# One transfer each for x and its transpose instead of two halves each

## The chip, the cores and the metric

The kernel runs on all 8 cores of one Trainium2 chip, without any exchange between them: cores 0 to 3 take the first sequence of the batch, cores 4 to 7 the second, and each writes 256 of its 1024 tokens. A core has TensorE (PE; its weight loads are PEld), VectorE (DVE), ScalarE (ACT), GpSimd (POOL) and SyncE (SP), which here only issues DMA. The metric is the device time of the slowest core in microseconds (us).

## The reference

Four blocks one after the other on x of 2 x 1024 tokens with 256 channels, with a conditioning vector `cond` of 64 numbers per sequence. The change concerns the loads of the first block:

```python
def _L0_cond_ref(x, cond, norm_w, up_w, down_w):
    scale = cond @ norm_w.T + 1.0
    ms = jnp.mean(x * x, axis=-1, keepdims=True)
    h = x * (scale[:, None, :] * jax.lax.rsqrt(ms + EPS))
    u = h @ up_w.T
    val, gate = jnp.split(u, 2, axis=-1)
    h = val * jax.nn.gelu(gate, approximate=False)
    hq = h + jax.lax.stop_gradient(act_quant(h) - h)          # 8-bit rows
    wq = down_w + jax.lax.stop_gradient(weight_quant(down_w) - down_w)   # ternary
    return hq @ wq.T + x
```

The second block is an adapter whose two matrices are generated from `cond` by weights `Wdd` and `Wdu` of 8.4 MB each; the third is attention with 16 heads and a SwiGLU feed-forward part; the fourth a layer norm with a conditioned bias.

## The kernel before

Each core holds all 1024 tokens of its sequence, its own 256 first, and runs block one, block two and the keys and values for all of them, and the rest for its own. The tokens are 8 tiles of 128 (`t`, lines 1246 to 1275), or two chunks of 512 (`W`). x comes in twice: token-major as `X` (128 partitions x 8 tiles x 256 channels, 8 KB a partition), which block one needs for the mean squares and the residual, and transposed as `XTR` (channels on the partitions), which feeds the up matmuls.

All loads are issued by SyncE, in program order, on one queue (lines 312 to 364). At the start that order is: `cond1`, 64 KB of `smallSB`, the first half of `XTR`, two of the four pieces of the up weights (`RAW`), the first half of `X`, the other two pieces, the down weights (`downRaw`, 1 MB), the rest of `smallSB`, and then the generator weights `genT`, 16 pieces of 1 MB, into a ring of four slots (`RING`). From the fifth piece on an issue waits until TensorE has used the piece four before it (line 322). The second halves of `XTR` and `X` are issued after the third and the fourth piece (lines 341 to 344).

What the loads set going: `split_xt` (line 711) on VectorE scales a chunk of `XTR` by `scale` and splits it into a high part `HH` and a low part `HL`, chunk 0 at the start and chunk 1 in tile 2 (line 851). `up_halves` (line 548) on ScalarE makes `upH` of each up piece and VectorE the low part `upL` (line 723). `mean_squares` (line 470) on ScalarE sums the squares of four tiles of `X`, for chunk 0 between the second and the third up piece (line 571), for chunk 1 in tile 2. Each half of x and of xT has a semaphore of its own (`ld_x`, `ld_xt`).

TensorE runs, per tile, two halves of up (line 1005: for value and gate, three passes of two matmuls each, line 1019), between them a number of generator pieces that the table `GEN_AT` gives (line 53; `generate`, line 1028, matmuls at line 1038), the turning of the quantised rows (line 1050) and the down matmuls (line 1060). The first piece is used in tile 1, after `sum_down` and `condition_rows` (lines 1249 and 1250), which need the down weights and the rest of `smallSB`; the last three in tile 6. Then come the adapter, the projections (line 980 holds their matmuls) and attention.

Of the kernel before, what the change touches and what calls it, by code (L numbers as in the profile page):

```python
# [15 lines left out]
F32 = mybir.dt.float32  # L16
F32R = mybir.dt.float32r
BF16 = mybir.dt.bfloat16
ALU = mybir.AluOpType
# [4 lines left out]
B, S, D, FF, C = 2, 1024, 256, 1024, 64  # L24
P = 128
W = 512
KD = D // P
NT = S // P
NC = S // W
# [103 lines left out]
def build(nc, xT, x, condT, smallW, upT, downT, genT, bddT, wdT, wuT, bduT, bd, bu,  # L133
          qkvT, woT, ghT, outT, outb, rows3, out):
    ctx = ExitStack()
    with ctx:
        def sem(name):
            return ctx.enter_context(nc.semaphore(name))
# [4 lines left out]
        def at(name, shape, dt, off):  # L143
            return nc.alloc_sbuf_tensor_at(name, shape, dt, offset=base + off)


        X = at("X", [P, NT, D], F32, 0)
# [10 lines left out]
        VEC = at("VEC", [P, 10], F32, c0 + 7 * KB + 256)  # L158
# [11 lines left out]
        xh_r = hid_r + 16 * KB  # L170
# [8 lines left out]
        HID = at("HID", [P, 2, FF], F32, hid_r)  # L179
        QB = at("QB", [P, 2, FF], BF16, hid_r + 8 * KB)  # L180
        QTS = at("QTS", [P, 2, FT, P], BF16, hid_r + 12 * KB)
        XTR = at("XTR", [P, NC, KD, W], F32, xh_r)
        HH = [at(f"HH{c}", [P, KD, W], F32R, xh_r + 8 * KB * (c + 1)) for c in range(NC)]
        HL = [at(f"HL{c}", [P, KD, W], F32R, xh_r + 8 * KB * (c + 1) + 4 * KB) for c in range(NC)]
        upH = at("upH", [P, KD, 2 * FF], F32R, up_r)
# [20 lines left out]
        qkvL = at("qkvL", [P, KD, 3 * D], F32R, qkv_r + 6 * KB)  # L206

        width = [P * n for _, n in SUBS]

        def per_sub(name, rows, cols, dt, places):  # L210
# [12 lines left out]
        def sub_view(u, banks, k):  # L223
# [43 lines left out]

        ld_cond, ld_scale, ld_small, ld_rows, ld_w3 = (sem(n) for n in (
            "ld_cond", "ld_scale", "ld_small", "ld_rows", "ld_w3"))
        ld_x = [sem(f"ld_x{i}") for i in range(NC)]  # L270
        ld_xt = [sem(f"ld_xt{i}") for i in range(NC)]
        ld_up = [sem(f"ld_up{i}") for i in range(4)]
        ld_down, ld_qkv, ld_base, ld_wo, ld_oo = (sem(n) for n in ("ld_down", "ld_qkv", "ld_base", "ld_wo", "ld_oo"))
        ld_ring = [sem(f"ld_ring{i}") for i in range(RING)]
# [36 lines left out]

        @block.sync
        def _(sp):
            def load_xt(c):
                sp.dma_start(XTR[:, c, :, :], xT[:, :, c * W:(c + 1) * W]).then_inc(ld_xt[c], 16)

            def load_x(c):
                sp.dma_start(X[:, 4 * c:4 * c + 4, :], x[:, 4 * c:4 * c + 4, :]).then_inc(ld_x[c], 16)

            def load_gen(d):  # L320
                if d >= RING:
                    sp.wait_ge(gen_mm, d - RING + 1)
                sp.dma_start(ring[:, d % RING, :], genT[d, :, :]).then_inc(ld_ring[d % RING], 16)

            def load_base():
                sp.wait_ge(up_split, 4)
                for t_, s_ in ((baseD, wdT), (biasD, bddT), (baseU, wuT), (biasU, bduT)):
                    sp.dma_start(t_[:, :], s_).then_inc(ld_base, 16)

            sp.dma_start(cond1[:, :], condT).then_inc(ld_cond, 16)  # L330
            sp.dma_start(smallSB[:, 0:D], smallW[:, 0:D]).then_inc(ld_scale, 16)
            load_xt(0)
            for s in range(4):
                sp.dma_start(RAW[:, s, :, :], upT[:, :, UPCOL[s]:UPCOL[s] + W]).then_inc(ld_up[s], 16)
                if s == 1:
                    load_x(0)
            sp.dma_start(downRaw[:, :, :], downT).then_inc(ld_down, 16)
            sp.dma_start(smallSB[:, D:], smallW[:, D:]).then_inc(ld_small, 16)
            for d in range(2 * PIECES):
                load_gen(d)  # L340
                if d == 2:
                    load_xt(1)
                if d == 3:
                    load_x(1)
                if d == 6:
                    load_base()
                if d == 9:
                    for t_, s_ in ((buB, bu), (outbB, outb)):
                        sp.dma_start(t_[:, :], s_.partition_broadcast(P).rearrange("p a n -> p (a n)")).then_inc(ld_rows, 16)
                    sp.dma_start(bdv[:, :], bd).then_inc(ld_rows, 16)  # L350
            sp.dma_start(qkvRaw[:, :, :], qkvT).then_inc(ld_qkv, 16)
            for i in range(3):
                sp.dma_start(w3[:, i, :], rows3[i:i + 1, :].partition_broadcast(P)
                             .rearrange("p a n -> p (a n)")).then_inc(ld_w3, 16)

            sp.wait_ge(proj_mm, 7)
            sp.dma_start(woRaw[:, :, :], woT).then_inc(ld_wo, 16)
            for s in range(4):
                sp.dma_start(ghRaw[:, s, :, :], ghT[:, :, UPCOL[s]:UPCOL[s] + W]).then_inc(ld_gh[s], 16)
            sp.dma_start(ooRaw[:, :, :], outT).then_inc(ld_oo, 16)  # L360
            for i in range(OT):
                sp.wait_ge(y_made, i + 1)
                sp.dma_start(out[:, i, :], Y[:, i, :]).then_inc(y_out, 16)
            sp.wait_ge(y_out, 16 * OT)
# [103 lines left out]
        @block.scalar  # L468
        def _(act):
            def mean_squares(c):  # L470
                act.wait_ge(ld_x[c], 16)
                for t in range(4 * c, 4 * c + 4):
                    if t >= 2:
                        act.wait_ge(ms0_made, t - 1)
                    nc.scalar.activation(junk[:, t % 2, :], X[:, t, :], ACT.Square,  # L475
                                         accum_out=ms0[:, t:t + 1]).then_inc(ms0_made, 1)
# [92 lines left out]
            up_halves(0)  # L569
            up_halves(1)  # L570
            mean_squares(0)
            up_halves(2)
            up_halves(3)
# [60 lines left out]
            def units(us):  # L634
                for kind, p, _, _, _ in us:
                    if kind == "W":
                        act.wait_ge(s1_mm, unit[0] + 1)
                        nc.scalar.activation(OH[:, p, :], PS[:, unit_bank(unit[0]), 0:OWN], ACT.Copy).then_inc(oh_made, 1)
                    if kind == "T":
                        act.wait_ge(s1_mm, unit[0] + 1)  # L640
                        nc.scalar.activation(QS[:, p, :], PS[:, unit_bank(unit[0]), 0:OWN],
                                             ACT.Copy).then_inc(s1_read[unit_bank(unit[0])], 1)
                    unit[0] += 1
# [40 lines left out]
        def _(dve):  # L684
            count = [0]

            def link(ins):
                count[0] += 1
                ins.then_inc(dve_step, 1)
                dve.wait_ge(dve_step, count[0])  # L690
# [18 lines left out]
            dve.wait_ge(scale_ready, 1)  # L709

            def split_xt(c):
                dve.wait_ge(ld_xt[c], 16)
                for k in range(KD):
                    link(nc.vector.tensor_scalar(HH[c][:, k, :], XTR[:, c, k, :], VEC[:, k:k + 1], None, ALU.mult))
                    last = nc.vector.scalar_tensor_tensor(HL[c][:, k, :], XTR[:, c, k, :], VEC[:, k:k + 1],
                                                          HH[c][:, k, :], ALU.mult, ALU.subtract)
                last.then_inc(xt_split, 1)

            split_xt(0)
            for s in range(4):  # L720
                c = UPCOL[s]
# [79 lines left out]
            def turned(n):  # L801
                _, first, p, pairs, bank, _ = TURNS[n]
                dve.wait_ge(turn_mm, n + 1)
                tokens = slice(P * first, P * first + W // pairs)
                nc.vector.tensor_copy(KS[:, p:p + pairs, tokens],
                                      PS[:, bank, :].rearrange("p (a n) -> p a n", a=pairs)).then_inc(turn_read[1], 1)
# [126 lines left out]
            for i in range(OT):  # L933
                last = nc.vector.tensor_scalar(XN5[:, i, :], PS[:, X2_BANK, D * i:D * i + D], rs3[:, i:i + 1], None, ALU.mult)
# [525 lines left out]
```

## Time and profile before

| | us |
|---|---|
| median of 2 runs | 233.51 (233.4 to 233.63) |
| the profiled execution | 234.81 |
| its span, slowest core (core 0) | 232.9 |
| spans of the 8 cores | 224.4 to 232.9 |
| TensorE busy, core 0 | 204.7 (88% of the span) |
| VectorE, ScalarE, GpSimd busy, core 0 | 142.8, 107.0, 59.1 |
| DMA moved, core 0 | 28.42 MB, mean 122 GB/s |

The page gives one execution on the slowest core. Busy shares are means over stages with different limits: the DMA engines of core 0 are full in the first 40% of the span and nearly idle behind it. What bounds a stage is read from the chain of waits, which is followed back from the last instruction, and from windows of time. In the timeline, SPq marks DMA issues of SyncE; the time given there is that of the issue, and when the data has landed is given apart.

### The profile page before, as it was taken

The page shows a single profiled execution, that of the slowest core. Times are in us where ns is not written, and L with a number is a line of the kernel's source. Part 1 is how long each engine was busy: PE and PEld are TensorE (multiplying, and loading weights), DVE is VectorE, ACT ScalarE, POOL GpSimd, SP SyncE. Part 2 cuts the span into 40 slices and gives each one's busy share as a digit, 9 for nine tenths or more (in the row PEclk, how much of TensorE's full clock was granted, in tenths as well). Part 3 has the DMA queues.
Part 4 walks back from the last instruction along what each step waited for, and adds up shares of the span by engine and source line. Part 5 has one row for each costly group of instructions (what it writes and reads, how often), then busy time and mean ns, then how long its engine had stood idle before and what let it go on. Part 6 is the DMA issues. An engine that isn't in the chain of part 4 may idle for free.

```text
span 232.9 us, 3871 instructions; the slowest of 8 cores (224.4 to 232.9 us)
## 1 busy us (share of the span) xinstructions
PE 204.7 (88%) x1529; PEld 146.3 (63%) x1529; DVE 142.8 (61%) x265; ACT 107.0 (46%) x217; POOL 59.1 (25%) x60
## 2 busy tenths in 40 slices
PE   6744899999999996997599989999999998989991
PEld 6532576677666762785488657565556654569990
DVE  2622599247739381999746878676988831046654
ACT  2142622152221420356367657675868798622110
POOL 1002000002101121744251250049999300010003
PEclk9987598899999997999889999997999999999997
DMA  5999999888699996000000196000000000000001
GB/s 112 214 202 288 270 373 267 292 288 234 225 194 335 343 332 255 3 0 0 0 3 0 13 300 275 3 0 0 3 1 3 0 3 0 3 0 0 3 0 45
DMA packets 7937, 28.42 MB, mean 122 GB/s; under 512 B 1008, under 2 KB 2480, under 8 KB 5616
## 3 DMA queue, kind: packets, MB, share of 16 engines
q1 hardware_dynamic: 7920, 28.19, 40.7%
q8 instruction: 12, 0.20, 0.4%
q14 instruction: 5, 0.04, 0.1%
HBM read 27.92 MB, written 0.26 MB: 121 GB/s over the span
## 4 chain that ended last, share of the span: by engine, by line
PE 61%; DVE 15%; DMA 11%; ACT 7%; issue 2%; SPq 1%; POOL 1%; POOLq 0%; DVEq 0%
PE PS L1019 15%; PE PS L980 7%; DMA RAW<-in_upT 7%; PE PS L1184 7%; PE PS L1231 6%; PE PS L1038 5%; PE PS L1386 5%; DMA ring<-in_genT 4%; PE PS L1152 3%; DVE NM L906 3%; PE PS L1342 3%; ACT PT L659 3%; PE PS L1060 3%; DVE wuL L694 2%; DVE XN L779 1%
## 5 line engine op out<-in xcount | busy, mean ns | idle before, releaser
L906 DVE TENSOR_REDUCE NM<-PS 128x1 f32<-128x512 f32 (+1 forms) x64 | 41.4, 686 | 11.3 <-PE PS L1184 11.0
L659 ACT ACTIVATE PT<-PS 128x512 f32<-128x512 f32 x64 | 33.8, 616 | 5.3 <-PE PS L1342 5.1
L1019 PE MATMUL PS<-upH,HH 128*128 128x512 f32 x64 | 22.9, 441 | 9.0 <-ACT upH L551 8.2
L1184 PE MATMUL PS<-KS,QS 64*128 64x256 f32 (+1 forms) x96 | 24.5, 368 | 1.7 <-DVE NM L906 1.1
L559 ACT ACTIVATE HID<-PS,st 128x512 f32<-128x512 f32 x16 | 10.9, 685 | 31.8 <-PE PS L1019 25.0
L383 POOL TENSOR_SCALAR st<-st 128x4 f32<-128x4 f32 (+2 forms) x8 | 1.5, 192 | 89.3 <-ACT junk L475 29.7
L813 DVE SCALAR_TENSOR_TENSOR HID<-PS,st,HID 128x512 f32<-128x512 f32 x16 | 12.0, 747 | 17.4 <-PE PS L1019 17.4
L1019 PE MATMUL PS<-upH,HL 128*128 128x512 f32 x64 | 21.5, 420 | 0.0
L1019 PE MATMUL PS<-upL,HH 128*128 128x512 f32 x64 | 21.2, 415 | 0.0
L1019 PEld LDWEIGHTS PS<-upH,HH 128*128 128x128 f32 x64 | 11.7, 204 | 14.7 <-issue 6.2
L1184 PEld LDWEIGHTS PS<-KS,QS 64*128 64x128 f32 x96 | 13.4, 188 | 10.1 <-issue 5.6
L1038 PE MATMUL PS<-ring,cond 128*32 128x256 f32 x256 | 18.1, 412 | 1.9 <-DMA ring<-in_genT 1.9
L1231 PE MATMUL PS<-PT,VS 128*32 128x256 f32 x256 | 18.0, 401 | 1.5 <-ACT OTS L647 1.0
L1342 PE MATMUL PS<-QS,KS 64*128 64x256 f32 x128 | 17.3, 316 | 0.9 <-ACT PT L659 0.9
L1019 PEld LDWEIGHTS PS<-upL,HH 128*128 128x128 f32 x64 | 12.8, 203 | 3.7 <-DVE upL L723 0.8
L1342 PEld LDWEIGHTS PS<-QS,KS 64*128 64x128 f32 x128 | 12.2, 189 | 4.6 <-ACT PT L659 2.5
L1019 PEld LDWEIGHTS PS<-upH,HL 128*128 128x128 f32 x64 | 12.9, 202 | 3.1
L566 ACT ACTIVATE QTS<-PS 128x1024 bf16<-128x1024 bf16 x8 | 8.2, 1022 | 11.1 <-PE PS L1050 11.1
L1038 PEld LDWEIGHTS PS<-ring,cond 128*32 128x32 f32 x256 | 7.2, 114 | 9.1 <-DMA ring<-in_genT 3.2
L1231 PEld LDWEIGHTS PS<-PT,VS 128*32 128x32 f32 x256 | 7.0, 112 | 7.7 <-ACT PT L659 3.0
L723 DVE TENSOR_TENSOR upL<-RAW,upH 128x1024 fp32r<-128x1024 f32 x4 | 4.9, 1225 | 10.7 <-ACT upH L551 10.6
L551 ACT ACTIVATE upH<-RAW 128x1024 fp32r<-128x1024 f32 x4 | 4.2, 1056 | 15.1 <-DMA RAW<-in_upT 15.1
(195 smaller groups left out, 422.2 us busy)
## 6 DMA issues: line engine op xcount, KB each, us to landing
ring<-in_genT SPq DMA_DIRECT2D x16, 1024.0 KB, 9.6
RAW<-in_upT SPq DMA_DIRECT2D x4, 512.0 KB, 13.6
ghRaw<-in_ghT SPq DMA_DIRECT2D x4, 512.0 KB, 7.5
XTR<-in_xT SPq DMA_DIRECT2D x2, 512.0 KB, 12.3
X<-in_x SPq DMA_DIRECT2D x2, 512.0 KB, 17.5
downRaw<-in_downT SPq DMA_DIRECT2D x1, 1024.0 KB, 18.9
ooRaw<-in_outT SPq DMA_DIRECT2D x1, 1024.0 KB, 10.2
qkvRaw<-in_qkvT SPq DMA_DIRECT2D x1, 768.0 KB, 10.5
```

The costliest lines, as they stand in the source:

```text
L559: nc.scalar.activation(HID[:, t % 2, half * W:(half + 1) * W], PS[:, (2 * u) % 3, :], ACT.Gelu, scale=rs0[:, t:t + 1]).then_inc(gelu_made, 1)
L566: nc.scalar.activation(QTS[:, v % 2, :, :].rearrange("p f n -> p (f n)"), PSB[:, 0:FF], ACT.Copy).then_inc(qt_read, 1)
L659: nc.scalar.activation(PT[:, e % PTS, :], PS[:, EXP_BANKS[e % 4], :], ACT.Exp, scale=0.25).then_inc(exp_made, 1)
L813: nc.vector.scalar_tensor_tensor(h, PS[:, (2 * u + 1) % 3, :], rs0[:, t:t + 1], h, ALU.mult, ALU.mult).then_inc(hid_made, 1)
L906: nc.vector.tensor_reduce(dst, src, AX.X, ALU.max, negate=True).then_inc(s1_read[bank], 1)
L980: mm = nc.tensor.matmul(dst, stationary[a], moving[b_], start=(first and n == 0), stop=(last and n == 2))
L1019: mm = nc.tensor.matmul(PS[:, n % 3, :], (HH, HL)[a][c][:, k, cols], (upH, upL)[b_][:, k, w:w + W], start=(a, b_, k) == (0, 0, 0), stop=(b ...
L1038: mm = nc.tensor.matmul(PS[32 * j:32 * j + 32, 4 + d // PIECES, 0:D], cond2[:, 32 * e:32 * e + 32], ring[:, d % RING, first:first + D], st ...
L1184: mm = nc.tensor.matmul(PS[:, bank, cols], QS[rows, p, P * a:P * a + P], KS[rows, p, keys], start=True, stop=True)
L1231: mm = nc.tensor.matmul(PS[32 * h:32 * h + 32, 7, 0:OWN], VS[:, kt, 4 * g + h, :], PT[:, (4 * J + h) % PTS, OWN * kk:OWN * kk + OWN], star ...
L1342: mm = nc.tensor.matmul(PS[:, EXP_BANKS[(e + j) % 4], OWN * kk:OWN * kk + OWN], KS[rows, p, P * kt:P * kt + P], QS[rows, p, :], start=True ...
L1386: mm = nc.tensor.matmul(PS[:, 5 + f % 3, OWN * vg:OWN * vg + OWN], (ghH, ghL)[a][:, k, ws], (A5H, A5L)[b_][:, k, :], start=(a, b_, k) == ( ...
```

## The change

The two halves of `XTR` become one transfer with 8 KB a partition, issued where the first half was, and the two halves of `X` one transfer, issued where its first half was. `XTR` is laid out as the source is (channel block, then all 1024 tokens), so a row is 8 KB instead of two of 2 KB per half; a row of `X` is 8 KB instead of 4 KB. The second halves behind generator pieces three and four go, and each pair of semaphores becomes one, on which both chunks wait. `split_xt` reads its chunk by columns.

```diff
@@ -179,7 +179,7 @@
         HID = at("HID", [P, 2, FF], F32, hid_r)
         QB = at("QB", [P, 2, FF], BF16, hid_r + 8 * KB)
         QTS = at("QTS", [P, 2, FT, P], BF16, hid_r + 12 * KB)
-        XTR = at("XTR", [P, NC, KD, W], F32, xh_r)
+        XTR = at("XTR", [P, KD, S], F32, xh_r)
         HH = [at(f"HH{c}", [P, KD, W], F32R, xh_r + 8 * KB * (c + 1)) for c in range(NC)]
         HL = [at(f"HL{c}", [P, KD, W], F32R, xh_r + 8 * KB * (c + 1) + 4 * KB) for c in range(NC)]
         upH = at("upH", [P, KD, 2 * FF], F32R, up_r)
@@ -267,8 +267,7 @@
 
         ld_cond, ld_scale, ld_small, ld_rows, ld_w3 = (sem(n) for n in (
             "ld_cond", "ld_scale", "ld_small", "ld_rows", "ld_w3"))
-        ld_x = [sem(f"ld_x{i}") for i in range(NC)]
-        ld_xt = [sem(f"ld_xt{i}") for i in range(NC)]
+        ld_x, ld_xt = sem("ld_x"), sem("ld_xt")
         ld_up = [sem(f"ld_up{i}") for i in range(4)]
         ld_down, ld_qkv, ld_base, ld_wo, ld_oo = (sem(n) for n in ("ld_down", "ld_qkv", "ld_base", "ld_wo", "ld_oo"))
         ld_ring = [sem(f"ld_ring{i}") for i in range(RING)]
@@ -311,11 +310,11 @@
 
         @block.sync
         def _(sp):
-            def load_xt(c):
-                sp.dma_start(XTR[:, c, :, :], xT[:, :, c * W:(c + 1) * W]).then_inc(ld_xt[c], 16)
-
-            def load_x(c):
-                sp.dma_start(X[:, 4 * c:4 * c + 4, :], x[:, 4 * c:4 * c + 4, :]).then_inc(ld_x[c], 16)
+            def load_xt():
+                sp.dma_start(XTR[:, :, :], xT).then_inc(ld_xt, 16)
+
+            def load_x():
+                sp.dma_start(X[:, :, :], x).then_inc(ld_x, 16)
 
             def load_gen(d):
                 if d >= RING:
@@ -329,19 +328,15 @@
 
             sp.dma_start(cond1[:, :], condT).then_inc(ld_cond, 16)
             sp.dma_start(smallSB[:, 0:D], smallW[:, 0:D]).then_inc(ld_scale, 16)
-            load_xt(0)
+            load_xt()
             for s in range(4):
                 sp.dma_start(RAW[:, s, :, :], upT[:, :, UPCOL[s]:UPCOL[s] + W]).then_inc(ld_up[s], 16)
                 if s == 1:
-                    load_x(0)
+                    load_x()
             sp.dma_start(downRaw[:, :, :], downT).then_inc(ld_down, 16)
             sp.dma_start(smallSB[:, D:], smallW[:, D:]).then_inc(ld_small, 16)
             for d in range(2 * PIECES):
                 load_gen(d)
-                if d == 2:
-                    load_xt(1)
-                if d == 3:
-                    load_x(1)
                 if d == 6:
                     load_base()
                 if d == 9:
@@ -468,7 +463,7 @@
         @block.scalar
         def _(act):
             def mean_squares(c):
-                act.wait_ge(ld_x[c], 16)
+                act.wait_ge(ld_x, 16)
                 for t in range(4 * c, 4 * c + 4):
                     if t >= 2:
                         act.wait_ge(ms0_made, t - 1)
@@ -709,10 +704,11 @@
             dve.wait_ge(scale_ready, 1)
 
             def split_xt(c):
-                dve.wait_ge(ld_xt[c], 16)
+                dve.wait_ge(ld_xt, 16)
+                tokens = slice(W * c, W * c + W)
                 for k in range(KD):
-                    link(nc.vector.tensor_scalar(HH[c][:, k, :], XTR[:, c, k, :], VEC[:, k:k + 1], None, ALU.mult))
-                    last = nc.vector.scalar_tensor_tensor(HL[c][:, k, :], XTR[:, c, k, :], VEC[:, k:k + 1],
+                    link(nc.vector.tensor_scalar(HH[c][:, k, :], XTR[:, k, tokens], VEC[:, k:k + 1], None, ALU.mult))
+                    last = nc.vector.scalar_tensor_tensor(HL[c][:, k, :], XTR[:, k, tokens], VEC[:, k:k + 1],
                                                           HH[c][:, k, :], ALU.mult, ALU.subtract)
                 last.then_inc(xt_split, 1)
 
```

On SyncE, at the head of its queue, stood the following. The names are destination and source, then partitions x elements.

```order
L315 DMA XTR<-in_xT 128x2x512
L334 DMA RAW<-in_upT 128x2x512 x2
L318 DMA X<-in_x 128x1024
L334 DMA RAW<-in_upT 128x2x512 x2
L337 DMA downRaw<-in_downT 128x2048
```

Now the same five places hold twice the elements in the first and the third row:

```order
L314 DMA XTR<-in_xT 128x2048
L333 DMA RAW<-in_upT 128x2x512 x2
L317 DMA X<-in_x 128x2048
L333 DMA RAW<-in_upT 128x2x512 x2
L336 DMA downRaw<-in_downT 128x2048
```

The places are the same; each of the two transfers has grown from 0.52 MB to 1.05 MB ahead of what follows it.

Further down SyncE's queue, behind the rest of the small weights, the generator pieces and the base matrices of the adapter stood so:

```order
L338 DMA smallSB<-in_smallW 64x1792
L323 DMA ring<-in_genT 128x2048 x3
L315 DMA XTR<-in_xT 128x2x512
L323 DMA ring<-in_genT 128x2048
L318 DMA X<-in_x 128x1024
L323 DMA ring<-in_genT 128x2048 x3
L328 DMA baseD<-in_wdT 128x256
```

And now:

```order
L337 DMA smallSB<-in_smallW 64x1792
L322 DMA ring<-in_genT 128x2048 x7
L327 DMA baseD<-in_wdT 128x256
L327 DMA biasD<-in_bddT 128x256
L327 DMA baseU<-in_wuT 128x256
```

Behind the small weights only generator pieces follow one another. The rows of the four other engines are the same in both kernels, in the same order.

## Rows read from the trace of the kernel before

**Rows 1.** Cores: spans and mean granted clock

```profile
core 0: 232.9 us, clock 0.943
...
core 7: 225.0 us, clock 0.984
```

**Rows 2.** Chain of waits, core 0, first 95 us: start, length, what

```profile
4.33 16.05 DMA RAW<-in_upT
...
24.81 6.32 PE PS L1019 x18
...
32.74 1.00 PE PS L1038 x16
...
81.48 8.99 DMA ring<-in_genT
```

**Rows 3.** Chain of waits, core 2, first 95 us

```profile
13.48 17.18 DMA ring<-in_genT
...
61.85 11.65 DMA ring<-in_genT
```

**Rows 4.** Timeline of SyncE, core 0: start us, length us, issue

```profile
1.76 0.58 SPq L315 DMA_DIRECT2D XTR<-in_xT  x1
...
3.69 0.60 SPq L318 DMA_DIRECT2D X<-in_x  x1
...
14.19 5.42 SPq L323 DMA_DIRECT2D ring<-in_genT  x3
19.65 0.92 SPq L315 DMA_DIRECT2D XTR<-in_xT  x1
...
33.80 13.08 SPq L323 DMA_DIRECT2D ring<-in_genT  x3
```

**Rows 5.** Tile XTR (both halves of xT), issue to landing

```profile
DMA to landing us min/median/max: 5.4/12.3/19.3
```

**Rows 6.** Tile X (both halves of x), the same line

```profile
DMA to landing us min/median/max: 12.4/17.5/22.6
```

**Rows 7.** Tile ring, first piece alone, the same line

```profile
DMA to landing us min/median/max: 17.3/17.3/17.3
```

**Rows 8.** Timeline of ScalarE, core 0, 8 to 24 us, idle in brackets

```profile
8.71 1.06 ACT L551 ACTIVATE upH<-RAW 128x1024 fp32r<-128x1024 f32 x1 [6.50 <-DMA RAW<-in_upT]
...
16.15 0.42 ACT L475 ACTIVATE junk<-X 128x256 f32<-128x256 f32 x1 [0.89 <-DMA X<-in_x]
...
20.40 1.06 ACT L551 ACTIVATE upH<-RAW 128x1024 fp32r<-128x1024 f32 x1 [2.54 <-DMA RAW<-in_upT]
23.04 1.06 ACT L551 ACTIVATE upH<-RAW 128x1024 fp32r<-128x1024 f32 x1 [1.58 <-DMA RAW<-in_upT]
```

**Rows 9.** Windows, core 0: length, engines busy, PEclk, DMA share, GB/s

```profile
20.00:27.00 7.00, 4.58 (x11) 3.06 (x12) 3.12 (x3) 3.27 (x4) 0.00 (x0) 0.66 1.02 272
28.00:32.00 4.00, 4.00 (x18) 3.35 (x17) 3.79 (x8) 1.85 (x3) 0.00 (x0) 0.87 0.99 393
34.00:44.00 10.00, 10.00 (x67) 7.33 (x66) 7.00 (x13) 1.71 (x2) 0.52 (x1) 0.83 0.95 263
44.00:65.00 21.00, 20.77 (x167) 14.01 (x165) 12.89 (x23) 7.08 (x15) 2.69 (x4) 1.00 0.81 268
65.00:92.00 27.00, 25.05 (x244) 16.55 (x240) 14.53 (x26) 6.80 (x9) 3.10 (x2) 0.97 0.97 300
```

**Rows 10.** DMA view, core 0, 8 to 16 us

```profile
DMA packets 604, 1.47 MB, mean 183 GB/s; under 512 B 43, under 2 KB 43, under 8 KB 595
```

**Rows 11.** DMA view, core 0, 20 to 27 us

```profile
DMA packets 292, 1.90 MB, mean 272 GB/s; under 512 B 33, under 2 KB 33, under 8 KB 108
```

**Rows 12.** Waits, core 0, 0 to 92 us: total, times, longest

```profile
PEld PS L1038 <- DMA ring<-in_genT: 3.2, 3, 1.9
...
DVE HH L714 <- DMA XTR<-in_xT: 2.1, 1, 2.1
...
PE PS L1038 <- DMA ring<-in_genT: 1.9, 2, 1.4
```

## The prediction

> **What bounds the kernel now.** I read the cores first: the slowest one sets the time, core 0 with a span of 232.9 us; the fastest, core 7, needs 225.0 us at a higher clock [rows 1]. The profiled execution took 234.81 us, so 1.9 us lie around the span, and it is 1.3 us above the median of 233.51 us. The sum below is made on the profiled execution and then carried to the median.
>
> Next the chain of waits of core 0 [rows 2]. It begins with 16 us of DMA for the up weights, the third piece of which lands at 20.4 us. From there TensorE leads: 18 up matmuls from 24.81 to 31.13 us, the first generator piece at 32.74, and so on until 81.48, where the chain waits for the last generator piece. On core 2 the chain does not pass the up weights, but waits for the first generator piece until 30.7 us and for another from 61.85 us [rows 3]. So two things run side by side at the start: up weights into TensorE, and the queue itself up to the first generator piece. On core 0 that piece is issued at 14.19 us and lands 17.3 us later, at 31.5 us [rows 4, 7]; TensorE takes it up at 32.74, so both paths arrive within 1.3 us of one another. Whatever shifts the queue shifts both.
>
> Third, the windows [rows 9]. The DMA engines are full from 8 us on: share 1.02 in 20 to 27 us and 0.95 in 34 to 44 us. TensorE is full from 34 us on: 10.00 of 10 us, then 20.77 of 21 us. So the start is a matter of how many bytes stand in the queue ahead of what is needed, and the stretch from 34 to 65 us is TensorE's, which hides DMA.
>
> **What is removed.** Two issues after the generator pieces go, the second half of xT at 19.65 us and that of x shortly behind. The second xT half lands 19.3 us after its issue, at 39.0 us [rows 4, 5], the second half of x at about 44 us (issued by 21.4 us, 22.6 us to landing) [rows 6]. VectorE waited for xT once, 2.1 us [rows 12], and that is the first half at the start: the second had landed long before its split was due. In 34 to 44 us TensorE was busy all the time [rows 9]. So the 1.05 MB that leave this stretch free nothing: price 0 us, and the cover is TensorE's own work. The generator pieces behind them are released by TensorE (the fifth is issued at 33.80, when the first has been used [rows 4]) and it is TensorE's pace that I expect to see there again. SyncE's issues are not on the path either: an x half takes it 0.60 us, and what it issues by 14 us lands at 31 us [rows 4, 7].
>
> **What is added.** The same 1.05 MB now stand in the queue early. 0.524 MB of xT stand ahead of all four up pieces; 0.524 MB of x ahead of the third and fourth; and both ahead of the down weights, the small weights and the first three generator pieces. So the first up pieces come later by the price of 0.52 MB, and the third and fourth and the first generator piece, which are on the two paths above, by the price of 1.05 MB.
>
> The price of a byte is not one number here. In 8 to 16 us, where x in rows of 4 KB and up weights in rows of 2 KB come in, the queue gave 183 GB/s [rows 10]. In 20 to 27 us, where rows of 8 KB make most of the bytes, 272 GB/s [rows 9, 11]. In 28 to 32 us, with generator rows of 8 KB alone, 393 GB/s [rows 9]. For 1.05 MB these give 5.7, 3.9 and 2.7 us. I take 3.9 us, because the added rows are of 8 KB and come while the up weights run among them, which is what 20 to 27 us is most like.
>
> Against that stands what the first halves save, now that their rows are of 8 KB too. The x half of 0.524 MB at 183 GB/s costs 2.9 us; at 272 GB/s 1.9 us; so 0.9 us are saved. If the row length has nothing to do with the rate, it is 0. For xT's half I take 0: it runs in the first 7 us, where the rows don't part it from the start-up.
>
> A rule on size would price it differently. By the Trainium skill, DMA: Bandwidth & Descriptors, the anatomy of one DMA, a transfer costs a fixed 2.0 us and its bytes at 436 GB/s; an estimate from that page is 3.2 us for a half, 4.4 us for a whole, 2.4 us in all for the two that grow. The trace does not agree with the fixed part in a full queue: the first 0.52 MB of up weights land at 8.7 us, 1.5 us behind xT's 7.2 us [rows 4, 5, 8].
>
> **The waits.** ScalarE's squares of the first four x tiles now wait for all of x, with the third and fourth up conversions (1.06 us each) behind them on the engine, and TensorE behind those. The squares begin at 16.15 us when x lands, and ScalarE then stood idle 2.54 us before the third up piece [rows 8]; the order in the queue stays x, then that piece, so the squares stay covered. Without that cover they would cost at most those 2.5 us less the gap that is left. VectorE's first split waits for all of xT, with its four upL subtractions behind it; it precedes the first up piece in the queue as before, and TensorE needs both. Neither adds to the sum.
>
> **Sum.** 3.9 - 0.9 + 0 = 2.9 us (unrounded 3.86 and 0.94). Does it reach the end? TensorE has no gap from 34 to 65 us that could take it up [rows 9], and the last generator piece is issued at 81.48 us, when TensorE releases its slot, so it moves along with TensorE; the 27 us to 92 us stay as they are. The TensorE waits for ring pieces, 3.2 us at the weight load and 1.9 us at the matmul [rows 12], move too. So the profiled execution goes to 237.7 us and the median to 236.4 us, +1.2%.
>
> **The rivals.**
>
> *Slower by more.* The added bytes run at the rate of 8 to 16 us, because it is the place in the queue and not the row length that makes it slow. Then 1.05 MB cost 5.7 us and nothing is saved: 239.2 us. It passes 2% (4.67 us) as soon as the net rate for the added bytes is under 225 GB/s. For it: the DMA engines are full at 183 GB/s there [rows 10], so the same engines do less per busy microsecond. Against: the rows are four times as long as xT's were and twice as long as x's.
>
> *No shift, or a little earlier.* The price goes by rows and not by bytes. Before, xT's half has 256 rows and x's 128, together 384; after, 128 and 128, together 256. In 8 to 16 us 604 packets less 43 tiny ones are 561 rows in 8 us, 70 a microsecond [rows 10]; 128 fewer would save 1.8 us, so 231.7 us, and between that and no gain I put it at 232.6. Against: in 20 to 27 us, at full engines too, 292 packets less 33 are 37 a microsecond [rows 11], so long rows do cost more. The change would then do what its rows promise and still be lost in the measurement.
>
> *Faster by over 2%.* The start neither moves nor waits, and the calmer queue from 34 us on ends the ring waits as well: 1.8 us and 5.1 us [rows 12] make 226.6 us. It needs every ring wait to vanish, though the last pieces are issued when TensorE frees a slot, and the DMA runs at share 0.97 from 65 to 92 us on other data [rows 9].
>
> **How the numbers follow.** The forecast, a shift between 1 and 4.67 us, gets 0.57; slower by more 0.25; no shift 0.13; faster 0.05. About 2%, 4.7 us, is what a measurement of this kernel can tell from no change. So faster by over 2% has 0.05, within 2% the forecast and no shift, 0.70, slower by over 2% 0.25. The forecast's own bounds are 2.7 - 0.9 = 1.7 us, or 235.2 us, and 5.7 us, or 239.2 us. The range goes from 233.0 to 239.2 us: below it lie the faster case and most of the no-shift case, above it the rest of the slower one, together 2 in 10. The predicted time is 236.4 us.
>
> **What would show it.** xT in one piece should land near 9 us instead of 7.2, x near 19 us instead of 16.1, the third up piece near 23 us, the first generator piece near 34.4 us instead of 31.5, and TensorE's first generator matmul near 35.6 us instead of 32.74. If the first two land late and the generator piece does not, the row price is wrong and the no-shift rival is right; if it lands at 36 us or later, the rate of 8 to 16 us is the right one. If the start is late by 3 us and the last generator piece at 90.5 us is not, the shift was taken up on the way, against the sum.

## The result and the profile after

| | before | forecast | after |
|---|---|---|---|
| median, us | 233.67 | 236.4 | 237.2 |
| ratio to before, 95% interval | | 1.012 | 1.0140 (1.0104 to 1.0176) |
| profiled execution, us | 234.81 | 237.7 | 236.11 |
| xT's (first) landing, us | 7.2 | near 9 | 9.4 |
| x's (first) landing | 16.1 | near 19 | 18.7 |
| third up piece there | 20.4 | near 23 | 20.0 |
| first generator piece lands | 31.5 | near 34.4 | 35.2 |
| first generator matmul | 32.74 | near 35.6 | 36.39 |
| last generator piece | 90.5 | near 93.4 | 92.9 |

The kernel is slower by 1.4%, 3.3 us, which is inside "within 2%". The rows below the profiled execution are those of its slowest core, core 0 before and core 4 after. The two profiled executions lie only 1.3 us apart, because that of before was 1.1 us over its median and that of after 1.1 us under its own; the size is taken from the medians, the places from the traces. Some executions run with a core at a lower clock; they are left out of every ratio, and the profiles of `e9_small_later` and `f3_rows_of_4k` are of such executions, each with one core at 0.916.

The cores after the change; each row is a core's span and its mean granted clock:

```profile
core 0: 224.0 us, clock 0.980
...
core 4: 234.2 us, clock 0.970
...
core 7: 222.7 us, clock 0.964
```

Core 0, the slowest before [rows 1], is now among the fastest. Which core is the slowest changes from one execution to the next; so one core is not compared with itself here, but slowest with slowest, and further down the mean of all eight (always of one profiled execution).

The chain of waits after, core 4 (start, length, what):

```profile
5.73 20.95 DMA RAW<-in_upT
...
28.48 6.30 PE PS L1015 x18
...
36.39 1.00 PE PS L1034 x16
...
85.12 7.78 DMA ring<-in_genT
...
92.94 1.07 PE PS L1034 x16
```

It has the form of [rows 2]. The DMA at its head ends at 26.7 us instead of 20.4, since it is now the fourth up piece that TensorE waits for, not the third. The up matmuls behind it take 6.30 us as before (6.32) and begin 3.7 us later, 28.48 against 24.81. So does the first generator piece, 36.39 against 32.74. At the last piece 2.4 us of the 3.7 are left (92.9 against 90.5).

The timeline of SyncE after, core 4 (start, length, issue):

```profile
1.76 0.57 SPq L314 DMA_DIRECT2D XTR<-in_xT  x1
...
4.13 0.84 SPq L317 DMA_DIRECT2D X<-in_x  x1
...
8.21 7.27 SPq L322 DMA_DIRECT2D ring<-in_genT  x4
```

And the landings, counted from the issue, of xT, of x, and of the first generator piece alone, by the tile view:

```profile
DMA to landing us min/median/max: 7.6/7.6/7.6
```

```profile
DMA to landing us min/median/max: 14.6/14.6/14.6
```

```profile
DMA to landing us min/median/max: 27.0/27.0/27.0
```

Added to their issues these are 9.4, 18.7 and 35.2 us. The first generator piece was issued 6.0 us earlier than on core 0 before (8.21 against 14.19 [rows 4]) and still landed 3.7 us later: the issue does not set its landing, the bytes ahead of it in the queue do.

The timeline of ScalarE after, core 4; the idle time ahead of a row stands in brackets:

```profile
15.63 1.06 ACT L546 ACTIVATE upH<-RAW 128x1024 fp32r<-128x1024 f32 x1 [3.66 <-DMA RAW<-in_upT]
18.75 0.42 ACT L470 ACTIVATE junk<-X 128x256 f32<-128x256 f32 x1 [2.06 <-DMA X<-in_x]
...
20.27 0.19 ACT L470 ACTIVATION_READ_ACCUMULATOR junk<-X 128x1 f32 x1
20.36 1.04 ACT L546 ACTIVATE upH<-RAW 128x1024 fp32r<-128x1024 f32 x1
26.71 1.06 ACT L546 ACTIVATE upH<-RAW 128x1024 fp32r<-128x1024 f32 x1 [5.31 <-DMA RAW<-in_upT]
```

The third conversion follows the squares with no idle time ahead of it; before, it had 2.54 us [rows 8]. Its piece was in memory at 19.98 us, so the squares held it up for 0.4 us. The fourth then waits 5.31 us for its piece, so that those 0.4 us cost nothing.

The windows after, core 4 (length; PE, PEld, DVE, ACT, POOL busy with counts; clock, DMA share, GB/s):

```profile
20.00:27.00 7.00, 2.39 (x6) 1.17 (x6) 1.23 (x1) 1.69 (x5) 1.23 (x2) 0.67 1.00 232
28.00:32.00 4.00, 3.52 (x8) 2.81 (x9) 2.19 (x3) 2.74 (x4) 0.00 (x0) 0.50 1.01 352
34.00:44.00 10.00, 10.00 (x80) 7.22 (x78) 9.51 (x15) 2.83 (x6) 0.52 (x1) 0.94 0.71 243
44.00:65.00 21.00, 20.77 (x161) 14.04 (x154) 11.28 (x22) 6.39 (x14) 2.69 (x4) 0.95 0.70 227
65.00:92.00 27.00, 27.00 (x254) 18.57 (x252) 16.66 (x30) 7.49 (x10) 3.10 (x2) 1.00 0.93 289
```

Against [rows 9] the DMA share of 34 to 65 us fell, from 0.95 and 0.81 to 0.71 and 0.70: the late halves are gone from there. TensorE is as busy as before in these two windows, 10.00 and 20.77 us. From 65 to 92 us it is busy 27.00 us instead of 25.05, but the window hides a part of its gaps: the one wait of these matmuls for a ring piece now ends at 92.94 us, just behind it.

The waits after, core 4, 0 to 95 us (total, times, longest):

```profile
DVE HH L710 <- DMA XTR<-in_xT: 2.8, 1, 2.8
...
PEld PS L1034 <- DMA ring<-in_genT: 1.4, 1, 1.4
...
PE PS L1034 <- DMA ring<-in_genT: 0.9, 1, 0.9
```

On the slowest cores the matmul waits for ring pieces went from 1.9 to 0.9 us [rows 12], which is 1.0 of the 1.2 us that were taken back between the first and the last generator piece. Between other cores it looks different: the mean of all eight is 2.0 us before, 1.3 here, and 2.0 again in a second profile of the changed kernel (`f1_changed_again`; waits for the first piece included). The wait of VectorE for xT grew from 2.1 to 2.8 us.

### The profile page after: what moved, and what is told of

It is laid out like the page before. It is cut to its first block, busy times and chain, and to the rows that moved or that the text cites. A ratio compares the mean times of both kernels' runs of the same rounds, so it can differ in the third digit from the quotient of the medians.

```text
span 234.2 us, 3869 instructions; the slowest of 8 cores (222.7 to 234.2 us)
## 1 busy us (share of the span) xinstructions
PE 200.2 (85%) x1529; PEld 143.8 (61%) x1529; DVE 143.1 (61%) x265; ACT 107.1 (46%) x217; POOL 59.5 (25%) x60
## 4 chain that ended last, share of the span: by engine, by line
PE 59%; DVE 14%; DMA 12%; ACT 6%; issue 4%; SPq 2%; POOL 1%; POOLq 0%; DVEq 0%; ACTq 0%
PE PS L1015 14%; DMA RAW<-in_upT 9%; PE PS L976 8%; PE PS L1180 6%; PE PS L1227 6%; PE PS L1382 5%; PE PS L1034 5%; PE PS L1148 3%; DMA ring<-in_genT 3%; DVE NM L902 3%; ACT PT L654 3%; PE PS L1338 3%; DVE XN L775 2%; PE PS L1056 2%; DVE X L767 1%
## 5 line engine op out<-in xcount | busy, mean ns | idle before, releaser
L1227 PE MATMUL PS<-PT,VS 128*32 128x256 f32 x256 | 17.1, 385 | 1.5 <-ACT OTS L642 1.1
L1034 PE MATMUL PS<-ring,cond 128*32 128x256 f32 x256 | 17.1, 397 | 0.9 <-DMA ring<-in_genT 0.9
```

The lines of the kernel that those rows point to most:

```text
L1034: mm = nc.tensor.matmul(PS[32 * j:32 * j + 32, 4 + d // PIECES, 0:D], cond2[:, 32 * e:32 * e + 32], ring[:, d % RING, first:first + D], st ...
L1227: mm = nc.tensor.matmul(PS[32 * h:32 * h + 32, 7, 0:OWN], VS[:, kt, 4 * g + h, :], PT[:, (4 * J + h) % PTS, OWN * kk:OWN * kk + OWN], star ...
```

## The experiments

All ratios are to the kernel before, on the same chip, with 95% intervals. Since the slowest core may be any core, some quantities are read beside them as means of the eight cores of the profiled execution: when the first generator piece lands, how long it is from the first generator matmul to the end of the last, and how long in this stretch TensorE is busy and its generator matmuls wait for ring pieces.

| kernel | piece lands, us | first to last, us | busy in it, us | ring waits in it, us | ratio |
|---|---|---|---|---|---|
| before | 29.9 | 58.4 | 56.4 | 1.7 | 1 |
| after; again (`f1_changed_again`) | 32.0; 32.5 | 57.3; 57.6 | 55.9; 55.4 | 1.0; 1.8 | 1.0140; 1.0141 |
| `e3_halves_early`; again (`f2_halves_early_again`) | 34.4; 34.1 | 57.9; 57.4 | 55.7; 55.8 | 1.8; 1.3 | 1.0176; 1.0147 |
| `e5_early_ballast` | 33.2 | 57.4 | 55.9 | 1.1 | 1.0122 |
| `e8_no_late_halves` | 30.3 | 57.5 | 55.9 | 1.3 | 0.9964 |
| `e4_late_ballast` | 30.1 | 59.7 | 56.6 | 2.8 | 1.0120 |
| `f3_rows_of_4k` | 28.9 | 58.8 | 56.3 | 2.1 | 0.9948 |

The busy time differs although the work is the same, and it goes with the granted clock: on the cores before and after that have the clock at 1.00 all through the stretch it is 54.9 to 55.4 us, on core 0 before, at 0.96, it is 57.6 us. The mean clock of the stretch is 0.976 before, 0.983 after, and 0.993 in the second profile.

### One part of the change alone

`e1_xt_whole` merges xT only; x stays in two halves.

```diff
-            load_xt(0)
+            load_xt()
...
-                if d == 2:
-                    load_xt(1)
```

> Only xT in one transfer; x stays in two halves, the second one late as before. Theory (bytes that stand early in the queue are paid for, late ones are free): 0.52 MB more ahead of the up weights and the first generator piece, at 272 GB/s 1.9 us, so about 235.6 us against 233.7. Rival (the price goes by rows, 128 rows instead of 256 for the early part): between 1.8 us faster and no change, 231.9 to 233.7 us.

Measured: 1.0154 (1.0091 to 1.0218). It was run once more beside other kernels:

> xT alone in one transfer, once more, because alone it came out at 1.5% with four usable runs, as much as the whole change. If the two parts add, it should be at about half of the changed kernel's distance, 0.7%, with x alone (0.8% measured) making the rest. If it is at 1.4% again, the parts do not add, and making x whole on top of it costs nothing.

Measured: 1.0077 (1.0036 to 1.0118). `e2_x_whole` merges x only:

```diff
                 if s == 1:
-                    load_x(0)
+                    load_x()
...
-                if d == 3:
-                    load_x(1)
```

> Only x in one transfer; xT stays in two halves, the second one late. Theory: 0.52 MB more at 272 GB/s cost 1.9 us and the longer rows of the first half give 0.9 us back, so +1.0 us, 234.7 us. Rival (the place in the queue sets a rate of 183 GB/s whatever the rows): +2.9 us, 236.6 us. If the two changes alone do not add up to the whole change (+3.3 us), one of them brings a wait of its own.

Measured: 1.0082 (1.0046 to 1.0117). Either part alone makes the kernel slower. With the second run of xT the two sum to 1.6%, close to the 1.4% of the whole; with the first they sum to 2.4%, more than the whole. How the price divides between xT and x is therefore not settled, only that neither is free.

### The bytes early, without the longer rows

`e3_halves_early` issues the four halves as they were, in rows of 2 and 4 KB, but all at the start.

```diff
             load_xt(0)
+            load_xt(1)
...
                     load_x(0)
+                    load_x(1)
...
-                if d == 2:
-                    load_xt(1)
-                if d == 3:
-                    load_x(1)
```

> All four halves early, in the same places of the queue as the two whole transfers have, but still as halves with rows of 2 KB and 4 KB: the changed kernel's bytes with the old rows. Theory: the full 3.9 us without the 0.9 us that long rows save, 237.6 us, so about 0.5 us above the changed kernel at 237.2. Rival (price by rows, 384 more rows than the kernel before has early, at 70 rows a us): +5.5 us, 239.2 us. Second rival (rows make no difference): the time of the changed kernel, 237.2 us.

Measured: 1.0176 (1.0134 to 1.0219). It was repeated on one chip with the changed kernel, so that the two differ by row length and transfer size, and in that the first waits need a half only instead of the whole:

> All four halves early, once more, against the changed kernel on the same chip: same bytes in the same places, 768 rows of 2 and 4 KB instead of 256 of 8 KB. The forecast's saving for long rows, twice 0.4 to 0.9 us, wants this kernel 1 to 2 us above the changed one. If rows make no difference the two agree within 0.5 us.

> The changed kernel once more, beside the kernel with early halves, the layout with rows of 4 KB and xT alone on one chip, so that they can be compared with one another. Expected as before: 1.4% above the kernel before.

Measured: 1.0147 (1.0113 to 1.0181) for the halves and 1.0141 (1.0105 to 1.0177) for the changed kernel. In time the two are not told apart. So the place in the queue makes the loss, and merging shows no share in it. In the traces the long rows do show: the first generator piece lands at 34.4 and 34.1 us with the old rows and at 32.0 and 32.5 us with rows of 8 KB, some 2 us earlier. How much of those 2 us reaches the end is left open: each of the two ratios is known to 0.8 us either way.

### The early bytes and the late bytes apart

`e5_early_ballast` is the kernel before with one more load of x's 1.05 MB, in rows of 8 KB, into memory that is free at the time, right behind xT's first half. The late halves stay.

```diff
             load_xt(0)
+            sp.dma_start(BAL[:, :, :], x).then_inc(ld_bal, 16)
```

> The kernel before, its late halves kept, with one more transfer of 1.05 MB in rows of 8 KB (x once more, into memory that nothing reads) right behind the first half of xT, ahead of the up weights: the gross price of early bytes, with nothing taken away late. The late ballast cost 1.2%, so two theories now part. A (early bytes are the whole effect, removing the late halves gives nothing back): the changed kernel's +1.4%, about 237 us on a before of 233.7. B (late bytes have a price too, so the change got about 2.8 us back where it removed them): 3.3 + 2.8 = 6.1 us gross, about 239.8 us.

Measured: 1.0122 (1.0069 to 1.0175). The chain of waits of its slowest core, core 3:

```profile
7.47 20.16 DMA RAW<-in_upT
...
84.15 7.95 DMA ring<-in_genT
```

This is the chain of the changed kernel: up weights until 27.6 us, TensorE, and the last generator piece. The extra bytes alone give a loss of the size of the whole change's. Its stretch from the first to the last generator matmul is about 1 us shorter than before (57.4 against 58.4), although the late halves still lie in it. Half of that is TensorE's busy time and half are ring waits; that the late start shortens them is not shown by one profile.

`e8_no_late_halves` goes the other way: the late halves are not loaded and nothing is added to the queue. GpSimd writes constants in their place, so the kernel leaves out the real tokens 512 to 1023.

```diff
-                if d == 2:
-                    load_xt(1)
-                if d == 3:
-                    load_x(1)
...
+            nc.gpsimd.memset(XTR[:, 1, :, :], 0.5).then_inc(ld_xt[1], 1)
+            nc.gpsimd.memset(X[:, 4:8, :], 0.5).then_inc(ld_x[1], 1)
```

> The kernel before without the two late transfers: the second halves of xT and x are not loaded, GpSimd writes constants there at the start instead, so the tokens 512 to 1023 are not the real ones; everything else as before. Theory A (they lie under TensorE's work): 233.7 us, within 0.5 us. Theory B (the queue is short of time until the generator pieces of tile 5): up to 2.8 us faster, 230.9 us. In the trace theory B wants shorter TensorE waits for ring pieces behind tile 4, theory A the same ones.

Measured: 0.9964 (0.9918 to 1.0010). The interval holds no change, and a gain of up to 0.8%, 1.9 us. Its waits, core 7, 0 to 95 us, and its window from 34 us on:

```profile
PEld PS L1036 <- DMA ring<-in_genT: 2.0, 2, 1.4
...
PE PS L1036 <- DMA ring<-in_genT: 0.9, 1, 0.9
```

```profile
34.00:44.00 10.00, 10.00 (x61) 7.13 (x60) 4.21 (x9) 1.71 (x2) 0.52 (x1) 0.69 0.61 180
```

The DMA share of 34 to 44 us is 0.61 instead of 0.95, TensorE is busy all the same, and the matmul waits for the ring are 0.9 us on this core, as on core 4 of the changed kernel. Over the eight cores the stretch from first to last is shorter by 0.9 us and the ring waits in it by 0.4 (1.7 to 1.3). The two profiles of the changed kernel differ by 0.8 us in these waits (1.0 and 1.8), so a gain from the removal is not shown.

`e4_late_ballast` adds the same 1.05 MB late, behind the second half of x.

```diff
                     load_x(1)
+                    sp.dma_start(BAL[:, :, :], x).then_inc(ld_bal, 16)
```

> The kernel before with one more transfer of 1.05 MB, x once more into memory that nothing reads, behind the second half of x: the late place of the queue carries twice the extra bytes. Theory (late bytes lie under TensorE's work): no change, 233.7 us, within 0.5 us. Rival (the queue as a whole bounds the first 90 us): 1.05 MB at 263 GB/s, +4.0 us, 237.7 us.

Measured: 1.0120 (1.0087 to 1.0152). Late bytes are not free either. Three views of its slowest core, core 1: from the chain of waits, from the waits, and two windows.

```profile
62.23 14.77 DMA ring<-in_genT
```

```profile
PEld PS L1042 <- DMA ring<-in_genT: 6.0, 3, 5.3
...
PE PS L1042 <- DMA ring<-in_genT: 4.8, 1, 4.8
```

```profile
44.00:65.00 21.00, 20.77 (x155) 14.34 (x154) 12.21 (x22) 7.08 (x15) 2.69 (x4) 1.00 0.97 328
65.00:92.00 27.00, 22.18 (x201) 15.06 (x204) 13.96 (x25) 6.01 (x8) 3.09 (x2) 0.87 0.88 280
```

From 44 to 65 us TensorE covers the load, 20.77 of 21 us as before, and the DMA engines fill up to a share of 0.97. The bill comes behind it: a generator piece issued at 62.23 us needs 14.77 us, TensorE waits 4.8 us for it in one piece, and is busy 22.18 of 27 us there. The cover that the stretch from 34 to 65 us gives was nearly used up by the bytes of before: one more megabyte and the ring pieces are late.

### Can the late start be hidden, or the start be made earlier?

`e7_before_piece_later` leaves the loads of before alone and uses the first generator piece half a tile later, with one more piece in tile 4.

```diff
-GEN_AT = ((0, 0), (1, 1), (1, 1), (1, 1), (1, 2), (2, 2), (3, 0), (0, 0))
+GEN_AT = ((0, 0), (0, 1), (1, 1), (1, 1), (2, 2), (2, 2), (3, 0), (0, 0))
```

> The kernel before with the first generator piece used half a tile later (GEN_AT: tile 1 takes one piece instead of two, tile 4 four instead of three). If the landing of the first piece holds TensorE in tile 1, as on six of the eight cores of the kernel before, those cores gain 1 to 2 us at the start and the kernel about 1 us, 232.7 us. If the up weights hold it just as late, no change at the start. Against it: each piece from the first one on is released later, so the ring can lose at the end what the start gains.

Measured: 1.0147 (1.0082 to 1.0212). The waits of its slowest core, core 3:

```profile
PEld PS L1038 <- DMA ring<-in_genT: 5.4, 2, 4.4
...
PE PS L1038 <- DMA ring<-in_genT: 4.4, 2, 3.9
```

A piece that is used later frees its slot later; the pieces behind it are issued later, and TensorE waits for them at the end. Slack at the start is paid for in the ring.

`e9_small_later` puts the rest of `smallSB` (0.46 MB) behind the first generator piece, and its use behind that piece's matmuls.

```diff
-            sp.dma_start(smallSB[:, D:], smallW[:, D:]).then_inc(ld_small, 16)
             for d in range(2 * PIECES):
                 load_gen(d)
+                if d == 0:
+                    sp.dma_start(smallSB[:, D:], smallW[:, D:]).then_inc(ld_small, 16)
...
                     sum_down()
-                    condition_rows()
...
                 if t == 1:
+                    condition_rows()
                     condition(range(2, 10)).then_inc(vec_mm, 1)
```

> The kernel before with the opposite of the change: 0.46 MB taken out of the early queue. The rest of the small weights is issued behind the first generator piece, and TensorE's condition_rows, which needs it, moves from before that piece to behind the second half of up in tile 1. The step from the down weights' landing to the small weights' landing is 2.1 us on core 0 before; theory (every early byte counts): the first generator piece lands about 2 us sooner and the kernel gains 1 to 2 us, 231.7 to 232.7 us. Rival (the third and fourth up piece alone set the start): no change.

Measured: 1.0091 (1.0040 to 1.0142). From the chain of waits and the waits of its slowest core, core 1:

```profile
11.29 16.43 DMA ring<-in_genT
```

```profile
PEld PS L1039 <- DMA ring<-in_genT: 4.3, 3, 1.9
...
PE PS L1039 <- DMA ring<-in_genT: 3.2, 2, 1.8
```

The first piece lands at 27.7 us, and on all eight cores between 26.2 and 28.4 us, so the mean is 27.4 us instead of 29.9. The kernel is slower all the same. The ring waits are larger than before (3.2 against 1.9 us at the matmul), and the use of the small weights has moved as well. In the profile the last generator matmul even ends earlier than before (87.1 us against 88.7, means of eight cores), so where the time goes stays open.

`f3_rows_of_4k` keeps the order of before and the halves, but lays out the up weights by pieces and xT by halves in memory ahead of the launch, so that their rows are 4 KB instead of 2 KB.

```diff
-                sp.dma_start(XTR[:, c, :, :], xT[:, :, c * W:(c + 1) * W]).then_inc(ld_xt[c], 16)
+                sp.dma_start(XTR[:, c, :, :], xT[:, c, :, :]).then_inc(ld_xt[c], 16)
...
-                sp.dma_start(RAW[:, s, :, :], upT[:, :, UPCOL[s]:UPCOL[s] + W]).then_inc(ld_up[s], 16)
+                sp.dma_start(RAW[:, s, :, :], upT[:, s, :, :]).then_inc(ld_up[s], 16)
```

> The kernel before with nothing moved in the queue, only longer rows: the host lays the up weights out by pieces and xT by halves, so that the four up pieces and both halves of xT come in rows of 4 KB instead of 2 KB (1536 rows become 768, 1280 of 1536 of them ahead of the third generator piece). If long rows save 0.9 us per 0.52 MB as the forecast took for x, 2.6 MB of early transfers save up to 4 us at the start and the kernel goes to 230 us; if only the fixed time between rows is saved (2 KB rows move as fast as 4 KB rows), under 0.5 us, 233 us. This is also the one version that could be faster than both kernels.

Measured: 0.9948 (0.9910 to 0.9986), the only kernel of this study that is faster than before, by 0.5%, and so faster than the changed one by 1.9% (1.0141 against 0.9948 on the same chip). The DMA view of its core 0 from 8 to 16 us:

```profile
DMA packets 584, 2.23 MB, mean 279 GB/s; under 512 B 63, under 2 KB 63, under 8 KB 560
```

Beside [rows 10], the same core and window before: 584 packets instead of 604, but 2.23 MB instead of 1.47. Over the eight cores the mean of this window goes from 221 to 280 GB/s. Rows go by at 70 and 65 a microsecond on core 0 (packets less those under 512 B), but at 87 and 66 in the mean of the eight: a longer row costs more, though less than in proportion to its bytes.

## Why the prediction was right, and where its steps missed

**The sign and the size.** Forecast +1.2% (2.9 us), measured +1.4% (2.4 to 4.1 us by the interval). The price is that of 1.05 MB ahead of the generator pieces, as the step on what is added had it: `e5_early_ballast` pays 1.2% for these bytes alone, with the other loads as before.

**The places.** xT at 9.4, x at 18.7, the first generator piece at 35.2 and its matmul at 36.39 us are within 0.8 us of the places named ahead. The third up piece is not: it was named for 23 us and was there at 20.0. On core 4 the delay fell on the fourth (26.7 us), and the chain went over to that piece. What reached TensorE was the same. This miss comes of comparing two different cores: in the mean of the eight, the third piece moved from 17.2 to 19.8 us, and to 20.4 in the second profile, which is the shift of 2.6 us that was named and somewhat more.

**The two terms of the price.** These are the terms that were mis-sized. The added bytes were put at 3.9 us, the longer rows at -0.9. By the landing of the first generator piece (means of 8 cores, two executions each, one of before) the bytes with old rows cost 4.2 to 4.5 us (34.1 and 34.4 less 29.9), and the rows give back some 2, so 2.1 to 2.6 us are left, where 2.9 were forecast. Both terms were too small and their errors offset each other, so that the net came out right is in part luck. The row term counted x's first half alone and put xT's at 0; how the 2 us divide was not tried. The lower bound of the price rests on a misreading: the 393 GB/s of 28 to 32 us are not of generator rows alone, since of the 264 packets there 28 are under 512 B and 59 more are under 8 KB.

The end is later by 3.3 us, more than the mean landing. That the slowest core counts may be a part of this: the later of each two neighbours moved by 3.3 to 3.7 us (last section). It does not explain it all: over the executions that the ratio of `f1_changed_again` uses, the mean of the eight spans moved as well, from 229.2 to 232.2 us, where the slowest moved by 3.3. What makes the rest stays open.

**"The 27 us to 92 us stay as they are, the ring waits move too."** On the slowest cores this step missed: they are 3.7 us apart at the first generator piece and 2.4 us at the last. Whether the late start itself takes something back is not settled. The stretch is 1.2 and 0.8 us shorter in the two profiles of the changed kernel (58.4 to 57.3 and 57.6). In the first, the ring waits in it fell from 1.7 to 1.0 us; in the second they are 1.8 us, as before, and all of the shortening is TensorE's busy time (56.4 to 55.4), which goes with the granted clock. By the forecast's own sign the sum stands: the last generator piece came at 92.9 us and not at 90.5. Behind it nothing is taken back: from the last generator matmul to the end the cores need 140.5 us before and 140.9 after (means).

**"The removed halves free nothing."** In time this is not contradicted: taken alone the removal gives 0.9964 (0.9918 to 1.0010), which is not separated from zero. The reason given, that TensorE's work covers these bytes at no price, holds for the bytes of before at most: the cover has no room to spare, since one megabyte more costs 1.2% (`e4_late_ballast`).

**"The squares stay covered."** Not quite: the third conversion starts 0.4 us late behind them, which the wait for the fourth piece hides. The forecast's order of the queue held, its gap of 2.5 us did not.

**The rivals.** *Slower by more* needed under 225 GB/s net for the added bytes; 3.3 us for 1.05 MB are 318 GB/s, and its reason, that the place in the queue and not the row length makes the early stretch slow, does not hold: with rows of 4 KB the same stretch gives 280 GB/s where it gave 221 (means of eight cores). *No shift, the price goes by rows* falls: the shift is there, and longer rows cost more than shorter ones, from 2 to 4 KB (66 a microsecond against 87) and from there to 8 KB (37 in [rows 11] against 70 in [rows 10], both core 0). *Faster* needed every ring wait to vanish and the start not to move; in the mean 1.3 and 2.0 us of matmul waits are left, and the start moved.

**The size rule.** By the Trainium skill, DMA: Bandwidth & Descriptors, anatomy of one DMA, the estimate was 2.4 us for the two transfers that grow; the page fits its two numbers to transfers issued from GpSimd, and those here are issued by SyncE. The measured 3.3 us has this figure at the lower end of its interval. By that estimate two transfers fewer would save two fixed costs; the times don't show that, since halves and wholes at the same place are 1.0147 and 1.0141.

**Early issue.** The same page, rules for kernel authors, advises to issue a transfer early and wait for it late, so that its fixed cost is overlapped. Here 1.05 MB issued early cost 1.2 to 1.4%, so these runs limit that advice to bytes that delay no others.

## What to carry to other kernels

In a queue that is full, a load that is needed late is paid by everything behind it when it is issued early: count the bytes ahead of the first transfer that an engine waits for, and put nothing there that can wait. A stretch in which a busy engine covers a DMA share of 0.8 to 0.95 is not free either, and adding to it is how to find out. A longer row at the same place in the queue (2 to 4 KB here) is worth trying before the order is changed.

## What the runs showed of the hardware that was not expected

From 8 to 16 us, with the engines full both times (DMA share 0.96 to 1.04 on every core), the mean of the eight cores goes from 221 to 280 GB/s when most rows are of 4 KB instead of 2 KB, while the rows go from 87 to 66 a microsecond (packets less those under 512 B). So neither the bytes nor the rows alone set the price there. Core 0, from which the forecast took its 183 GB/s, was one of three slow cores (0, 2 and 5, at 181 to 183 GB/s); the other five had 230 to 270 GB/s with the same loads.

Neighbouring cores do not get their first piece at the same time. In the profile after, neighbours (0 and 1, 2 and 3, and so on) differ by 4.2 to 5.6 us in the landing of the first generator piece, before by 0.3 to 3.3 us. The later core of each two moved from 30.8 to 34.5 us in the mean, the earlier one from 29.0 to 29.6. In the second profile of the changed kernel the earlier ones moved too, to 30.9, and the later ones to 34.1, and neighbours differ by 0.3 to 5.4 us; without the late halves (`e8_no_late_halves`), where nothing is added, by 0.7 to 5.0 us. So one profile each does not show that the change makes it more uneven. Since the slowest core is the metric, a delay that falls on one of two neighbours counts in full. What sets which core is late was not tried.
